# Last attention in half-channel steps over both sequences, and another order in relative attention

## What was changed

In relative attention TensorE issues both position additions one after the other ahead of the beside work and the second transpose, the position product ahead of the third, and the fourth transpose last; ScalarE and VectorE are reordered to match. In the last attention a step takes two states of both sequences for one half of the channels, so that each bank is written from one set of rows; the drive is in one part, whole, a step ahead. The C rows, waits and layouts follow from that. The three additions for the second half of the first unit's u go from GpSimd to VectorE, after `pick`.

```diff
@@ -1425,20 +1425,19 @@
                         transpose(p - 1, 0)
                     if p < NQ:
                         add_position(p, 0)
+                        add_position(p, 1)
                     for what, b in beside(p):
                         make(what, b, p)
                     if 1 <= p <= NQ:
                         transpose(p - 1, 1)
-                    if p < NQ:
-                        add_position(p, 1)
-                    if 1 <= p <= NQ:
-                        transpose(p - 1, 2)
                     if p + 2 < NQ:
                         position(p + 2, p)
                     if 1 <= p <= NQ:
-                        transpose(p - 1, 3)
+                        transpose(p - 1, 2)
                     if 2 <= p < NQ + 2:
                         weigh(p - 2)
+                    if 1 <= p <= NQ:
+                        transpose(p - 1, 3)
 
             @block.scalar
             def _(act):
@@ -1493,10 +1492,11 @@
                         exps(p, 1)
                     for what, b in beside(p):
                         keep(what, b)
+                    if p < NQ:
+                        exps(p, 2)
                     if 1 <= p <= NQ:
                         turn(p - 1, 2)
                     if p < NQ:
-                        exps(p, 2)
                         exps(p, 3)
 
             @block.gpsimd
@@ -1583,18 +1583,19 @@
                         maximum(p, 1)
                     if p % NG == 0 and p >= NG:
                         invert(p // NG - 1)
+                    if p < NQ:
+                        maximum(p, 2)
                     for what, b in beside(p):
                         keep(what, b)
                     if 1 <= p <= NQ:
                         turn(p - 1, 1)
                     if p < NQ:
-                        maximum(p, 2)
                         maximum(p, 3)
-                    if 1 <= p <= NQ:
-                        turn(p - 1, 3)
                     if p + 2 < NQ:
                         for i in range(2):
                             rotate(p + 2, i)
+                    if 1 <= p <= NQ:
+                        turn(p - 1, 3)
         s.barrier()
...
+        def blocks(a):
+            return a.rearrange("p (q b i) -> p q b i", q=2, i=HALF)
+
+        def mixed(a):
+            return a.rearrange("p (b q i) -> p q b i", q=2, i=HALF)
+
+        def added(N, k):
+            return (KC - 1) * (2 * N + k) - (KC - 1 if N else 0)
...
-                def drive(g, second):
-
+                def drive(g):
                     U, j = g // STEPS, g % STEPS
-                    M, q = g // 2, j % 2
-                    if second:
-                        pe.wait_ge(half_mm, 2 * (g + 1))
-                    else:
-                        if j == 0:
-                            pe.wait_ge(dtuT_sb, 2 * U + 2)
-                        pe.wait_ge(diag_sb, M + 1)
-                        if g >= 2:
-                            pe.wait_ge(scanned, NK * (g - 1))
-                    for tc in range(TC):
-                        for half in range(2):
-                            k = 1 - half if second else half
-                            rows = slice(HALF * half, HALF * (half + 1))
-                            dst = db[:, 2 * (g % 2) + k, :].rearrange("p (n t) -> p n t", n=2)
-                            ins = mm(dst[:, :, tc * P + HALF * half:tc * P + HALF * (half + 1)],
-                                     dtuT[U % 2][rows, q, tc, k * P:(k + 1) * P], diag[rows, M % NDIAG, q * TC + tc, :, rows],
-                                     start=True, stop=True, tile_position=(HALF * half, 0), skip_group_check=True)
-                            if tc == TC - 1:
-                                ins.then_inc(dbu_mm if second else half_mm, 1)
+                    M, k = g // 2, j % 2
+                    if j == 0:
+                        pe.wait_ge(dtuT_sb, 2 * U + 2)
+                    pe.wait_ge(diag_sb, M + 1)
+                    if g >= 2:
+                        pe.wait_ge(scanned, 2 * (g - 1))
+                    for b in range(T // HALF):
+                        for q in range(2):
+                            rows = slice(HALF * q, HALF * (q + 1))
+                            dst = db[:, 2 * (g % 2) + q, :].rearrange("p (n t) -> p n t", n=2)
+                            ins = mm(dst[:, :, b * HALF:(b + 1) * HALF], dtuT[U % 2][rows, b // TC, b % TC, k * P:(k + 1) * P],
+                                     diag[rows, M % NDIAG, b, :, rows], start=True, stop=True, tile_position=(HALF * q, 0),
+                                     skip_group_check=True)
+                            if b == T // HALF - 1:
+                                ins.then_inc(dbu_mm, 1)
 
                 def sum_states(g):
                     U, j = g // STEPS, g % STEPS
-                    m, q = j // 2, j % 2
+                    m, k = j // 2, j % 2
                     if m == 0:
                         if U:
-                            pe.wait_ge(gated, 2 * (U - 1) + q + 1)
+                            pe.wait_ge(gated, 2 * (U - 1) + k + 1)
                         else:
                             pe.wait_ge(counted, 1)
-                        pe.wait_ge(ud_sb, 2 * U + 2)
-                        for tc in range(TC):
-                            for k in range(NK):
-                                mm(yT[:, q, tc * DI + k * P:tc * DI + (k + 1) * P],
-                                   ud[:, k, q * T + tc * P:q * T + (tc + 1) * P], c["ident"][:], start=tc == k == 0,
-                                   stop=False, is_transpose=True, skip_group_check=True)
-                    for k in range(NK):
-                        pe.wait_ge((hc_dve, hc_pool)[k], g + 1)
+                        pe.wait_ge(ud_sb, 2 * U + k + 1)
+                        for i in range(2 * TC):
+                            mm(yT[:, k, i * P:(i + 1) * P], ud[:, k, i * P:(i + 1) * P], c["ident"][:], start=i == 0, stop=False,
+                               is_transpose=True, skip_group_check=True)
+                    for q in range(2):
+                        pe.wait_ge((hc_dve, hc_pool)[q], g + 1)
                         for n in range(2):
                             for tc in range(TC):
-                                ins = mm(yT[:, q, tc * DI + k * P:tc * DI + (k + 1) * P],
-                                         h[:, (NK * g + k) % NH, n, tc * P:(tc + 1) * P], c["ident"][:], start=False,
-                                         stop=m == NPAIR - 1 and n == 1, is_transpose=True, skip_group_check=True)
+                                i = q * TC + tc
+                                ins = mm(yT[:, k, i * P:(i + 1) * P], h[:, (2 * g + q) % NH, n, tc * P:(tc + 1) * P],
+                                         c["ident"][:], start=False, stop=m == NPAIR - 1 and n == 1, is_transpose=True,
+                                         skip_group_check=True)
                     ins.then_inc(y_mm, 1)
...
-                drive(0, False)
+                drive(0)
                 for g in range(LAST + 1):
                     U, j = g // STEPS, g % STEPS
                     N, V = U + 1, U - 1
-                    drive(g, True)
                     if g < LAST:
-                        drive(g + 1, False)
+                        drive(g + 1)
                     if N < UNITS:
                         if g == 0:
...
                 def silu_u(N, k):
-                    act.wait_ge(conv_sb, (KC - 1) * (2 * N + k + 1))
+                    if N == 0 and k == 1:
+                        act.wait_ge(conv_dve, KC - 1)
+                    else:
+                        act.wait_ge(conv_sb, added(N, k) + KC - 1)
                     ac(u[:, k, :], u[:, k, :], ACT.Silu, bias=W[N % 2]["cb"][:, k:k + 1]).then_inc(u_act, 1)
...
                 def take_low(N):
                     act.wait_ge(low_mm, N + 1)
                     if N:
-                        act.wait_ge(bc_st, 16 * N)
+                        act.wait_ge(bc_st, 32 * N)
                         act.wait_ge(dt_mm, 2 * N)
-                    ac(low[:], pj[0:DR + 2 * NS, 0, :], ACT.Copy).then_inc(low_sb, 1)
+                    ac(mixed(low[:]), blocks(pj[0:DR + 2 * NS, 0, :]), ACT.Copy).then_inc(low_sb, 1)
...
@@ -2164,7 +2169,7 @@
                     if m == 0:
                         act.wait_ge(dt_sb, 2 * U + k + 1)
                     if M >= NDA:
-                        act.wait_ge(scanned, 4 * (M - NDA + 1))
+                        act.wait_ge(scanned, 4 * (M - NDA) + 2 * k + 2)
                     for n in range(2):
...
                 def store(N):
                     sp.wait_ge(low_sb, N + 1)
-                    sp.dma_start(scratch[N % 2].rearrange("q n t -> n q t"), by_seq(low[DR + NS:, :])).then_inc(bc_st, 16)
-                    sp.wait_ge(bc_st, 16 * (N + 1))
-
-                def read_c(g):
-                    U, m, q = g // STEPS, g % STEPS // 2, g % 2
-                    if g >= NCS:
```

(105 more changed lines are left out.)

## What the kernel has to compute

```python
# feed-forward part of layer 2: relative attention
p = (pe @ wp).reshape(2 * Ss - 1, H, HD)
ac = jnp.einsum('bihd,bjhd->bhij', q, k)
bd_full = jnp.einsum('bihd,phd->bhip', q, p)
bd = bd_full[:, :, jnp.arange(Ss)[:, None], rel]
att = jax.nn.softmax((ac + bd) * scale, axis=-1)
...
# attention of layer 3: a selective state-space layer, forward and on the reversed sequence
u = sum((u_pad[:, k:k + L, :] * conv_w[:, k] for k in range(d_conv))) + conv_b
u = jax.nn.silu(u)
dbc = u @ xproj_w.T
dt = jax.nn.softplus(dbc[..., :dt_rank] @ dt_w.T + dt_b)
dA = jnp.exp(dt[..., None] * A)
dBu = (dt * u)[..., None] * Bm[:, :, None, :]
h = dA_t * h + dBu_t          # for each time step
y = jnp.einsum('bdn,bn->bd', h, C_t) + u * D
return y * jax.nn.silu(z) @ out_w.T
```

## The kernel as it stood

| | |
|---|---|
| time, median of 3 runs | 3726.19 us (3725.26 to 3732.69) |
| profiled execution, its time | 3727.64 us |
| profiled execution, span | 3725.5 us |
| mean granted TensorE clock | 0.959 |
| relative attention, stretch 1345 to 1995 us | 650 us, PE busy 622.17, DVE 404.94, ACT 321.73, POOL 207.34 |
| last attention, stretch 2866 to 3400 us | 534 us, PE busy 471.62, DVE 486.04, ACT 409.76, POOL 443.95 |
| first scan, last scan (start) | 2595.3 us, 3464.6 us |
| waits of the scans for the addends dBu | 78.4 us, 76 times |

### Its profile

One profiled execution on the slowest core, in us unless ns is written; L12 is line 12 of the kernel. 1 busy time (PEld: TensorE's weight loads), 2 busy tenths in 40 slices (PEclk: granted clock), 3 DMA queues, 4 the chain that ended last, 5 costly groups with the idle time before them and its releaser, 6 DMA issues. The chain is left out here.

```text
span 3725.5 us, 70175 instructions
## 1 busy us (share of the span) xinstructions
PE 3281.5 (88%) x24256; PEld 2211.2 (59%) x24256; DVE 2434.3 (65%) x5375; ACT 1953.5 (52%) x5211; POOL 1836.6 (49%) x1981
## 2 busy tenths in 40 slices
PE   6889997869999989999997999996888888888776
PEld 3656653647777756666664444444666666666565
DVE  4889843556666656666664444446899899899425
ACT  4667765466666634444445000007777777876123
POOL 2556622337777743333330000003888888887664
PEclk8999998889999999999999999997999999999887
DMA  4888830030000000000001786751553222222423
GB/s 134 221 220 235 231 95 11 1 78 1 2 1 1 1 1 1 1 2 2 1 2 47 161 154 149 152 121 50 120 124 92 80 80 78 78 78 83 133 82 114
DMA packets 314376, 299.50 MB, mean 80 GB/s; under 512 B 74217, under 2 KB 229801, under 8 KB 313770
## 3 DMA queue, kind: packets, MB, share of 16 engines
q1 hardware_dynamic: 309418, 285.54, 31.1%
q0 software_dynamic: 4608, 9.48, 0.8%
HBM read 236.41 MB, written 58.53 MB: 79 GB/s over the span
## 5 line engine op out<-in xcount | busy, mean ns | idle before, releaser
L2436 DVE TENSOR_TENSOR_SCAN a_h<-a_dA,a_dBu_psum 128x512 f32<-128x512 f32 x512 | 594.8, 1201 | 79.2 <-PE a_dBu_psum L1986 78.4
L1247 POOL TENSOR_SCALAR a_probs<-a_probs,a_row_inv 128x128 f32<-128x128 f32 (+1 forms) x512 | 380.7, 767 | 164.3 <-DVE a_row_inv L1210 164.3
L2306 POOL TENSOR_TENSOR a_h<-a_h,main_g 128x512 f32<-128x512 f32 x256 | 379.1, 1481 | 127.5 <-DVE a_h L2436 121.9
L1986 PE MATMUL a_dBu_psum<-a_B_diag,a_dt_u_turned 64*128 64x128 f32 x4096 | 335.7, 292 | 68.7 <-DVE a_h L2436 67.6
L179 POOL TENSOR_TENSOR main_g<-main_g,main_s 128x512 f32<-128x512 f32 x28 | 44.0, 1606 | 649.7 <-ACT main_g L161 649.7
L1516 POOL TENSOR_TENSOR r_position_q<-r_turned_q 128x512 f32<-128x512 f32 x128 | 159.9, 1270 | 387.5 <-DVE r_turned_q L1561 387.5
L1713 DVE SCALAR_TENSOR_TENSOR m_hidden<-m_h_psum,m_gate_spread 128x512 f32<-128x512 f32 x256 | 176.8, 691 | 263.6 <-PE m_h_psum L1651 251.2
L1986 PEld LDWEIGHTS a_dBu_psum<-a_B_diag,a_dt_u_turned 64*128 64x128 f32 x4096 | 264.5, 188 | 134.6 <-issue 101.3
L1473 ACT ACTIVATE r_probs<-r_logits_psum,r_neg_max 128x256 f32<-128x256 f32 x512 | 235.5, 476 | 141.0 <-DVE r_neg_max L1567 141.0
L1152 ACT ACTIVATE a_probs<-a_logits,a_neg_max 128x128 f32<-128x128 f32 (+1 forms) x512 | 226.7, 446 | 128.1 <-DVE a_neg_max L1196 128.1
L1567 DVE TENSOR_REDUCE r_neg_max<-r_logits_psum 128x2 f32<-128x512 f32 x256 | 164.8, 686 | 183.7 <-PE r_logits_psum L1383 183.7
(11 more groups left out here) (519 smaller groups left out, 7618.4 us busy)
## 6 DMA issues: line engine op xcount, KB each, us to landing
m_gate_spread<-m_gate_rows SPq DMA_DIRECT2D x64, 1024.0 KB, 8.3
main_g<-a_b_c_rows SPq DMA_DIRECT2D x256, 256.0 KB, 3.2
a_band_rows<-main_g SPq DMA_DIRECT2D x64, 512.0 KB, 4.1
a_B<-a_band_rows SPq DMA_DIRECT2D x192, 128.0 KB, 3.3
a_A<-a_band_rows SPq DMA_DIRECT2D x192, 128.0 KB, 3.2
f_x_expert<-f_x_rows SPq DMA_DIRECT2D x16, 322.5 KB, 2.8
f_x_rows<-a_zero SPq DMA_DIRECT2D x16, 320.0 KB, 5.0
f_stage_w<-L_ffn_up_weights SPq DMA_DIRECT2D x9, 512.0 KB, 7.3
```

The source lines that it names most:

```text
L1247: ins = nc.gpsimd.tensor_scalar(pr[:, h % NPR, tile[t]], pr[:, h % NPR, tile[t]], rinv[:, p % NST, q:q + 1], None, ALU.mult)
L1986: ins = mm(dst[:, :, tc * P + HALF * half:tc * P + HALF * (half + 1)], dtuT[U % 2][rows, q, tc, k * P:(k + 1) * P], diag[rows, M % NDIAG, ...
L2306: tt(h[:, r, :, :], h[:, r, :, :], Cs[:, g % NCS, :, :], ALU.mult).then_inc(hc_pool, 1)
L2436: nc.vector.tensor_tensor_scan(flat, dA[:, M % NDA, q, k, :, :].rearrange("p n t -> p (n t)"), db[:, 2 * (g % 2) + k, :], 0.0, ALU.mult, A ...
```

## Expected

It took TensorE to bound relative attention and VectorE's scans and multiplications to pace the last attention. From 3726.2 us, less 8 (relative attention), less 8 (last attention), plus 2 (start), it predicted 3712 us, between 3682 and 3727.

## Timing with the edit

About level: a run takes 0.41% less time than it did.

The whole change took 3715.14 us in the median of 11 runs (3706.78 to 3722.62) against 3728.0 us for the kernel before in as many runs on the same chips. The ratio is 0.9959, with a 95% interval from 0.9949 to 0.9969, so 12 to 19 us faster. The profiled execution took 3714.13 us, with a span of 3711.6 us and a mean granted clock of 0.956.

What follows compares the result with a forecast made beforehand.

Steps and rivals of the forecast that it cites:

- Relative attention, 8 us net: Relative attention: the second addition of positions fills TensorE's 25.9 us wait for reciprocals; after new waits, 8 us net gained.
- 7 us for the sums' copy: Relative attention: the position product will wait for VectorE's copy of the sums, about 0.5 us a sequence, 7 us in all.
- The 10 us for the first transpose of a step: Relative attention: it may wait for VectorE's copy after its rotations, 0.1 to 0.2 us in 64 steps, near 10 us.
- the wait should mostly change its name: Last attention: scans, idle 78.4 us for addends, would wait instead for the sum four steps before; chain the same length.
- The 8 us allowed there: Last attention: finer waits, ScalarE's earlier decays and one seam less gain 0.1 us in each of 76 waits, 8 us.
- The start, 2 us lost: Start of the last attention: three additions behind VectorE's `pick` make the first projection about 2 us later.
- The way to the other side: Relative attention: ScalarE's last exponentials delay the next logits 0.5 us in each of 64 steps, 3732 us; slower, chance 0.09.

## Looking back

### Why the prediction was right, and where its steps were not

**The main cause: a wait of TensorE in relative attention that other work now fills.** TensorE stood 25.9 us, in 15 waits, before the transpose of the reciprocal sums. With that transpose alone put behind the second addition of positions, the kernel was 29 us faster (ratio 0.9923), the stage 25.5 us shorter. With the new order of relative attention alone it was 14 us faster (0.9962), and with the new last attention alone 3 us (0.9992, 0.9983 to 1.0001). So nearly all of the measured 12 to 19 us is relative attention. In the stretch whose busy time was read, 25.9 us of waits went and 9.6 us of busy time with them, and 20.5 us of other idle time came: 15.0 of the stage's 16.0 us.

**The total held** (3712 us forecast against 3715.14 us; 14 us less was forecast, 3728.0 - 3715.14 = 13 us came), but by terms that missed in both directions: relative attention gave 16.0 us where 8 us were forecast, the last attention 3 us where 8 us were, the start cost 0.9 us where 2 us were, and some 4 us were lost outside these stretches, which no term had. That the sum came within 3 us is luck in part.

**Relative attention, 8 us net: the mechanism was right, the size half.** The wait went, as forecast. Of the costs, the position product's waits were put at 7 us for the sums' copy. They measured 5.6 us for that copy, and 6.4 us more for VectorE's copies of k and of the output, which the forecast passed over, 12.0 us together. The 10 us for the first transpose of a step, behind VectorE's rotations, did not come: the trace has one such wait, of 0.9 us. TensorE's logits take until the copy is there. And a gain was missed: one block of TensorE work in place of two. In this order both additions took 3.65 us from start to the next start, where two took 1.93 us each, 0.21 us in each of 64 steps, 13 us by this reckoning, and TensorE's busy time in the stretch fell by 9.6 us. The Trainium skill names a reason in TensorEngine Tiling (Array Packing), section Key Properties: a change of the tiling mode drains the engine. The additions use 64 rows and the transposes between them 128, and the new order has one change of mode fewer in a step. The traces agree, but no run moved the modes alone. That the new order costs more than it must is shown: with the old order and only the late transpose TensorE was idle for 7.3 us in the stretch, with the new order for 23.1 us. 12.0 us of it are the waits of the position product, 6.3 us short ones before the logits (below).

**Last attention, "the wait should mostly change its name": right.** 78.4 us for the addends became 84.1 us for the sum of four steps before. With the products summed two steps behind in place of three (3704.8 us, ratio 0.9925) no scan waited for a sum any more. That shows that the sum, which stood behind the extra work and which a scan needs for its buffer, had taken the drive's place at the end of the chain.

**The 8 us allowed there were not 8.** The new last attention alone gave 3 us, start included. The seam was thought to help at each wait. A drive in one block takes 1.16 us against twice 0.71 us, but in the steps with extra work TensorE was behind already and had run the second part and the next first part back to back before (16 records in 1.16 us at 3061.11 us of the trace before), so there it saved little: the waits in a unit went from 0.99, 0.97, 0.96, 1.01 and 0.97 us to 0.80, 0.73, 0.97, then 1.61 or, where the clock fell, 3.08, and 0.96 us. The long one was missed altogether. It comes behind step 13 of a unit's 16, where TensorE transposes dt times u and waits for GpSimd's product, for 2.23 us where it waited 1.34 us. Two rows of the kernel before, and one of the kernel after:

```profile
2853.06 2.51 POOL L2317 TENSOR_TENSOR a_dt<-a_dt,a_exp 128x512 f32<-128x512 f32 x2 [2.07 <-ACT a_exp L2150]
...
2862.50 1.09 PE L1951 MATMUL a_pj_psum<-main_ident,a_dt_u 128*128 128x128 f32 x8 [1.35 <-POOL a_dt_u L2325]
```

```profile
2838.56 2.50 POOL L2325 TENSOR_TENSOR a_dt<-a_dt,a_exp 128x512 f32<-128x512 f32 x2 [2.69 <-ACT a_exp L2155]
```

Counted from the scan of step 8, TensorE comes there 0.5 us sooner (at 17.6 us, before at 18.1 us), and GpSimd ends its second product 0.4 us later (at 19.8 us, before at 19.4 us). It lost that before its additions to dt, the rows above, which wait for ScalarE's exponential and start at 10.4 us, before at 10.0 us; from there on it takes 9.4 us in both. With both of GpSimd's products of dt and u in step 10, in place of one in step 10 and one in step 11, the kernel took 3692.71 us (0.9902) and the scans' stretch 842.9 us in place of 866.2 us. Some 6 us of these 23.3 us are falls of the clock that no longer came, by the estimate from the units' times (last section). So GpSimd's order had more to give than the drive.

**The start, 2 us lost: 0.9 us.** The additions do come behind VectorE's `pick`, as forecast. But `pick` got faster, for GpSimd is idle beside its end: from the end of ScalarE's exponential to its last operation's end it takes 12.0 us, where it took 13.7 us, and its last addition takes 0.69 us that took 1.45 us. The Trainium skill says in SBUF — State Buffer, section Who interferes with whom, that a VectorE instruction with two inputs in SBUF contends with GpSimd's reads; the two durations agree with it.

**The way to the other side came, at a fifth of its price.** ScalarE's last exponentials were feared to hold the next logits for 0.5 us in each of 64 steps. The list of waits names one of 0.3 us only, but the timeline of the kernel after has shorter ones:

```profile
1618.92 0.65 PE L1395 MATMUL r_transposed_psum<-main_ident,r_probs 128*128 128x128 f32 x4
...
1619.32 0.21 ACT L1472 ACTIVATION_READ_ACCUMULATOR r_probs<-r_logits_psum,r_neg_max 128x1 f32 x1
...
1619.67 1.15 PE L1374 MATMUL r_logits_psum<-r_k,r_q_masked 32*128 32x256 f32 x16
```

TensorE has done with the transpose at 1619.57, ScalarE with the last exponential's sum at 1619.53, and the logits start 0.14 us behind that, at 1619.67. In 61 steps there is such a gap of 0.10 us, 6.3 us in all. In the old order the logits start 0.14 us behind ScalarE's last exponential too, but TensorE's own work ends just then, and a gap is left in 3 steps only.

### What to carry to other kernels

When a wait is to be filled, try first to move only the instruction that waits: here the transpose alone brought 25.5 us, a new order of everything around it 16.0 us. Before an instruction is taken off the end of a chain, list all that the waiting engine's semaphores ask for, buffers too. The next one may stand behind the same work, and the wait keeps its length under a new name. And where one engine is made quicker in a fixed order, look for the place where it then meets a slower one; here one line of GpSimd's order was worth more than the rebuilt stage.

### What the hardware showed

The granted clock of TensorE fell at some of the longer stops at step 13 of a unit. Around one of them in the kernel after, busy time of each engine, granted clock and DMA:

```profile
2845.50:2848.00 2.50, 0.27 (x6) 0.08 (x3) 2.50 (x4) 0.32 (x1) 2.50 (x3) 0.93 0.06 22
2848.00:2850.00 2.00, 2.00 (x10) 2.00 (x11) 0.47 (x1) 0.61 (x2) 2.00 (x2) 0.50 0.44 154
2850.00:2852.00 2.00, 2.00 (x18) 1.83 (x18) 0.44 (x1) 2.00 (x4) 1.89 (x2) 0.74 0.23 81
```

TensorE did 0.27 us of work in 2.5 us, and then ran at 0.50, the lower level of 1.2 GHz, for 2 us and more: the eight transposes took 1.97 us, not 1.09 us, and the unit from one step 13 to the next 55.7 us, not 54.3 us. With the whole change this followed 3 of 14 stops of 2.23 us, and the first unit's of 3.36 us. In the kernel before it followed none of 14 stops of 1.34 us, but the first unit's of 3.80 us. With GpSimd's two products both in step 10 it followed none (14 stops of 1.00 us, one of 1.69 us).

With the whole change and the sums two steps behind, the stops were 2.48 us long, and the clock fell at 11 of 14. Two stretches behind such stops, one without a fall and one with:

```profile
2842.50:2844.50 2.00, 2.00 (x18) 1.83 (x18) 0.56 (x1) 1.31 (x3) 2.00 (x2) 1.00 0.71 244
...
2895.00:2897.00 2.00, 1.87 (x9) 1.87 (x10) 0.68 (x2) 0.60 (x1) 2.00 (x3) 0.54 0.69 235
```

The unit from the first to the second took 52.6 us, those with a fall 54.2 us. So the same stop can leave the clock up or bring it down. Nor is it this place alone: with the new relative attention alone, and the old last attention, the clock fell once at 2921.6 us, where TensorE had just stood for 1.99 us. The Trainium skill, in TensorE: Matmul & The Clock Gate, section HAM oscillation, tells of a matmul kernel whose clock falls in its waits for DMA, so that the next burst starts at the lower level. The falls here are of that kind, behind shorter stops: 2.2 and 2.5 us, where the waits there are about 3 to 5 us.
